# Local attention: VectorE's first sine half of the rotation placed between the maxima and the biases

**Profiler page.** One profiled execution on the slowest core, in us unless ns is written; L12 is line 12 of the kernel. 1 busy time (PEld: TensorE's weight loads), 2 busy tenths in 40 slices (PEclk: granted clock), 3 DMA queues, 4 the chain that ended last, 5 costly groups with the idle time before them and its releaser, 6 DMA issues.

```text
span 1155.5 us, 28201 instructions
## 1 busy us (share of the span) xinstructions
PE 1037.2 (90%) x8896; PEld 624.2 (54%) x8896; DVE 901.2 (78%) x1416; ACT 787.0 (68%) x2012; POOL 591.2 (51%) x541
## 2 busy tenths in 40 slices
PE   4899999999998969999999979986999999997995
PEld 2445455454553336666666665433666666666442
DVE  2658778778785687999999965656999999995785
ACT  3555665666665458999999974226999999996344
POOL 4001101011010377999999952118899999993222
PEclk9999999999999999999999999998999999998998
DMA  6000000000000011111111101010111111110001
GB/s 176 1 10 2 10 10 0 9 9 0 9 1 1 1 47 23 35 29 36 27 36 27 35 20 40 1 28 19 31 38 27 36 27 36 27 30 17 0 28 47
DMA packets 62066, 28.63 MB, mean 25 GB/s; under 512 B 41098, under 2 KB 52148, under 8 KB 62004
## 3 DMA queue, kind: packets, MB, share of 16 engines
q1 hardware_dynamic: 62004, 27.86, 11.3%
HBM read 8.82 MB, written 2.10 MB: 9 GB/s over the span
## 4 chain that ended last, share of the span: by engine, by line
PE 50%; issue 17%; DVE 16%; POOL 7%; ACT 4%; DMA 3%; SPq 1%; DVEq 1%; POOLq 1%; ACTq 0%
PE ps_b L1199 6%; PE ps_b L1347 6%; PE ps_a L412 5%; PE ps_a L391 4%; PE ps_a L415 4%; PE ps_a L402 4%; PE ps_b L1356 4%; PE ps_b L1269 3%; DVE b_ss L1534 3%; PE ps_b L1253 3%; PE ps_b L1294 3%; POOL b_qk L1134 3%; DVE a_nmax L712 3%; PE ps_a L378 2%; DVE b_rc L1527 2%
## 5 line engine op out<-in xcount | busy, mean ns | idle before, releaser
L1443 ACT ACTIVATE b_probs<-ps_b,b_bias,b_rn 128x128 f32<-128x128 f32 x512 | 226.4, 465 | 19.1 <-DVE b_bias L1548 19.1
L712 DVE TENSOR_REDUCE a_nmax<-ps_a 128x2 fp32r<-128x1024 f32 x128 | 156.1, 1219 | 83.6 <-PE ps_a L391 69.1
L600 ACT ACTIVATE a_probs<-ps_a 128x512 f32<-128x512 f32 x256 | 145.0, 601 | 98.3 <-PE ps_a L402 97.1
L1115 POOL TENSOR_TENSOR b_rn<-b_rn,b_mhalf 128x16 f32<-128x16 f32 x64 | 187.2, 2925 | 0.7 <-POOL b_rn L1110 0.7
L1560 DVE TENSOR_TENSOR b_probs<-b_probs,b_rden 128x512 f32<-128x512 f32 x128 | 145.4, 1175 | 2.2
L282 POOL TENSOR_TENSOR a_og<-a_outs,a_rden 128x512 f32<-128x512 f32 x16 | 20.4, 1277 | 245.1 <-DVE a_rden L759 245.1
L1199 PE MATMUL ps_b<-b_wqkv,b_hT 128*128 128x512 f32 x256 | 127.1, 621 | 5.4 <-DVE b_rs L1529 5.4
L1121 POOL TENSOR_TENSOR b_qk<-b_rc,b_rs 128x512 f32<-128x512 f32 x64 | 81.4, 1272 | 64.4 <-DVE b_rs L1529 64.3
L402 PE MATMUL ps_a<-a_qT,a_kT 97*128 97x512 f32 x256 | 108.6, 465 | 4.1 <-ACT a_probs L600 3.2
L1443 ACT ACTIVATION_READ_ACCUMULATOR b_probs<-ps_b,b_bias,b_rn 128x1 f32 x512 | 108.3, 211 | 0.0
L1127 POOL TENSOR_TENSOR b_qk<-b_rc,b_rs 128x512 f32<-128x512 f32 x64 | 107.0, 1672 | 0.0
(11 more groups left out here) (122 smaller groups left out, 2259.8 us busy)
## 6 DMA issues: line engine op xcount, KB each, us to landing
b_vmix<-b_v SPq DMA_DIRECT2D x128, 128.0 KB, 2.3
a_qT<-a_nmax SPq DMA_DIRECT2D x256, 0.5 KB, 2.0
a_xstage<-in_x SPq DMA_DIRECT2D x8, 256.0 KB, 2.8
out_x<-xtok SPq DMA_DIRECT2D x8, 256.0 KB, 2.3
b_wqkv<-in_wqkv SPq DMA_DIRECT2D x2, 768.0 KB, 5.9
c_w<-in_w SPq DMA_DIRECT2D x2, 341.0 KB
b_xpos<-in_xpos SPq DMA_DIRECT2D x1, 512.0 KB, 7.3
b_wo<-in_lwo SPq DMA_DIRECT2D x2, 256.0 KB, 5.9
```

The lines of the kernel that those rows point to most:

```text
L600: act.activation(probs[:, h // G, h % G, t, :], ps[:, ST_BANK + i % NST, :], ACT.Exp, scale=SM_SCALE).then_inc(exp_ready.sem, 1)
L712: dve.tensor_reduce(nmax[:, h, 2 * half:2 * half + 2], ps[:, S_BANK:S_BANK + 2, :], AX_X, ALU.max, negate=True).then_inc(max_ready.sem, 1)
L1115: pool.tensor_tensor(rn[:, t, :], rn[:, t, :], mhalf[:], ALU.pow).then_inc(rn_link.sem, 1)
L1443: act.activation(probs[:, t % 2, e, :], ps[:, S_BANK + r, a * P:(a + 1) * P], ACT.Exp, scale=rn[:, t, h:h + 1], bias=bias[:, t % 2, e:e + ...
```

**Starting point.**

- median of three runs: 1159.63 us (1157.68 to 1161.04)
- the profiled execution: 1157.34 us
- its span: 1155.5 us
- PE busy: 1037.2 us (90%)
- DVE busy: 901.2 us (78%)
- ACT busy: 787.0 us (68%)
- POOL busy: 591.2 us (51%)
- DVE biases, line 1548: x64, first at 415.5 us, last at 1052.6 us
- DVE sine half, line 1528: x64, 681 ns median

**Computes.**

```
q = l2norm(q) * qs;  k = l2norm(k) * ksc
q = q * cos * scale + rotate_half(q) * sin * scale
k = k * cos / scale + rotate_half(k) * sin / scale
sim = einsum('bhwid,bhwjd->bhwij', bq, bk)      # windows of 64, keys of this and the last window
sim = where(mask, -max, sim)
attn = softmax(sim, axis=-1)
out = einsum('bhwij,bhwjd->bhwid', attn, bv)
```

**Patch.** The rotation takes a list of its parts. The product for the first half of the columns with sines ("low") is issued between the maxima and the biases; the product with cosines ("whole") and the other half ("high") stay at the end of the step. The three still count on one semaphore, and the two waits ahead of the rotation stand ahead of each of its two places.

```diff
-        def rotate(n, t):
+        def rotate(n, t, *parts):
...
             dve.wait_ge(sq_ready.sem, sq_ready.tile(n, t, 1))
             dve.wait_ge(k_link.sem, k_link.tile(n, t - 2, 1))
-            dve.tensor_tensor(c, x, cos, ALU.mult).then_inc(rot_ready.sem, 1)
-            dve.tensor_tensor(s[:, :, :, 0:hd], x[:, :, :, hd:LD], sin[:, :, :, 0:hd], ALU.mult).then_inc(rot_ready.sem, 1)
-            dve.tensor_tensor(s[:, :, :, hd:LD], x[:, :, :, 0:hd], sin[:, :, :, hd:LD], ALU.mult).then_inc(rot_ready.sem, 1)
+            for part in parts:
+                if part == "low":
+                    dve.tensor_tensor(s[:, :, :, 0:hd], x[:, :, :, hd:LD], sin[:, :, :, 0:hd], ALU.mult).then_inc(rot_ready.sem, 1)
+                elif part == "high":
+                    dve.tensor_tensor(s[:, :, :, hd:LD], x[:, :, :, 0:hd], sin[:, :, :, hd:LD], ALU.mult).then_inc(rot_ready.sem, 1)
+                else:
+                    dve.tensor_tensor(c, x, cos, ALU.mult).then_inc(rot_ready.sem, 1)
...
             if there(MAX_LAG):
                 maxima(*back(n, t, MAX_LAG))
+            if there(ROT_LAG):
+                rotate(*back(n, t, ROT_LAG), "low")
+            if there(MAX_LAG):
                 biases(*back(n, t, MAX_LAG))
             if there(OUT_LAG):
                 on, ot = back(n, t, OUT_LAG)
                 add_x(on, b + (t - OUT_LAG) // TT, ot)
             if there(ROT_LAG):
-                rotate(*back(n, t, ROT_LAG))
+                rotate(*back(n, t, ROT_LAG), "whole", "high")
```

**Estimate beforehand.** The prediction took VectorE to bound the local attention's steady steps, its wait for its own maxima costing 12.9 us over 48 steps. Some 11.5 us would come back: 1159.6 - 11.5 is 1148 us, range 1144 to 1158.

**After the run.** Faster: a run takes 1.5% less time than it did.

The kernel after takes 1142.62 us (median of six runs, 1139.74 to 1143.19) against 1159.08 us for the kernel before in the same runs: a ratio of 0.9851, with a 95% interval of 0.9835 to 0.9867. That is 16.5 us faster, some five microseconds more than forecast, and outside the forecast range of 1144 to 1158 us.

A forecast was written before the change was run, and what follows sets the result against it.

The forecast's parts named there:

- VectorE's wait of 0.28 us between maxima and biases: Local attention's steady steps: VectorE waits for its own maxima before forming biases; most of the 0.28 us was to go.
- the biases come later by some 0.3 us: On ScalarE's side: behind the moved half product the biases would start at about 609.42 instead of 609.10, 0.32 us later.
- ScalarE's slack of 0.59 us: Time between the end of ScalarE's last exponential (612.94) and the start of the reciprocals that need it (613.53).
- this slack is just used up: Later biases take 0.32 us, the removed wait 0.28 us, together 0.60 us of slack; little or no new wait appears.
- VectorE bounds the kernel: Local attention's steady steps: VectorE's instructions run almost gapless, the 0.28 us wait its only marked idle time; it paces GpSimd and TensorE.
- 11.5 of 12.9 us over 48 steps: VectorE's wait for its maxima comes 48 times and costs 12.9 us; some 11.5 us were expected back.
- the other 16 tiles: Tiles near the ends of the two layers, said to wait for other engines and give nothing.
- held back 1.4 us in all: Of the 12.9 us of VectorE's wait only some 11.5 us were expected to come back.

**Why the prediction fell short.**

**What it had right.** It said that the change is faster, that VectorE's wait of 0.28 us between maxima and biases goes, that the biases come later by some 0.3 us at a cost in ScalarE's slack of 0.59 us, and that this slack is just used up. After the change the wait is gone, the biases come 0.24 us later, and the reciprocals start right behind the last exponential, on average 0.10 us later in their step than before. A kernel with a product nearly twice as long in the same place ran at 1175.76 us, with a wait of 0.74 us at the reciprocals: the slack was read rightly to within about 0.1 us.

**The step that failed: "VectorE bounds the kernel", with its own wait as the only thing to gain.** The forecast took the gain to be that one wait, 11.5 of 12.9 us over 48 steps, with nothing at the other 16 tiles: 1148 us. Measured were 16.5 us and 1142.62 us. With the wait alone taken away (biases formed from the maxima of the tile before) the kernel took 1157.2 us, a ratio of 0.9994 (0.9982 to 1.0006): VectorE only waited 0.48 us at the next instruction instead, for TensorE's output projection. The forecast had not asked what comes due just behind the wait. In the kernel before, the projection ends at 609.22 us and the addition that reads it starts at 609.42 us, 0.15 us behind the end of the bias; that small delay was all that could be seen of it:

```profile
608.16 1.06 PE L1294 MATMUL ps_b<-b_oT,b_wo 128*128 128x128 f32 x8
...
609.42 0.61 DVE L1567 TENSOR_TENSOR xs<-ps_b,xs 64x128 f32 x2
```

The trace of the kernel before held this test already. The 48 waits belong to the 48 steps of the program's loop: there the bias starts 1.43 to 1.51 us behind the maxima's start, and two or three register and wait instructions of VectorE's own queue (lines 1544 and 1546, for example at 608.86, 608.95 and 609.04 us) stand between the maxima's end and the bias. The sixteen other tiles lie ahead of the loop and behind it; nothing stands between the two there, and the bias starts 1.25 or 1.26 us behind the maxima's start. The forecast had put the missing wait down to other engines. Three of these tiles in each layer belong to the full steps, and their steps take 8.33 to 8.52 us all the same, since the addition waits there 0.29 to 0.47 us for TensorE:

```profile
464.71 1.21 DVE L1539 TENSOR_REDUCE b_nmax<-ps_b 128x8 f32<-128x1024 f32 x1
...
465.95 0.17 DVE L1548 TENSOR_TENSOR b_bias<-b_nmax,b_rn 128x8 f32<-128x8 f32 x1
...
466.47 0.61 DVE L1567 TENSOR_TENSOR xs<-ps_b,xs 64x128 f32<-64x128 f32 x2 [0.35 <-PE ps_b L1294]
```

**The main cause.** Two limits stood within about 0.1 us of each other. One is VectorE's own order with its wait: 8.30 us a step, measured with the half product moved behind the biases, where the addition no longer waits for TensorE. The other is a ring of about 8.4 us a step: residual addition, rotation, TensorE's projection, scores and output projection, and the addition again. It closes directly within one step, and over GpSimd's keys within two (16.8 us in the chain of waits of the kernel before). With one operation of GpSimd left out, which shortened its way by 0.13 us, the step stayed at 8.405 us: the direct way alone holds it. A half product ahead of the addition is out of the ring's stretch between the addition and the rotation's end; a half product between maxima and biases also fills VectorE's wait. The change does both, because the place is both. Each alone gave little: the wait removed, 0.016 us a step; the half product ahead of the addition but behind the biases, 0.118 us (1150.87 us). Both together, without the delay of the biases, gave 0.322 us (1139.49 us), and the change itself 0.285 us.

That the pair gives more than twice the sum is what shows two limits rather than one. What is left fits the way over GpSimd with one half product less: (16.8 - 0.60) / 2 = 8.1 us a step, an estimate from the chain of waits before, where 8.10 us were measured with both edits and 8.13 us with the change. That GpSimd's additions merely met VectorE's divisions less often is not the cause: the two divisions take 2.31 us a step before and after.

**The size.** The steady steps gave 52 x 0.28 = 14.5 us, where the forecast had 11.5 us. VectorE's stretch from the maxima to the addition, the half product not counted, fell from 1.77 to 1.39 us in the second layer: 0.31 us at the bias, and 0.07 us at the addition, which the forecast did not have. Over 52 steps that is about 20 us. Of it 0.10 us a step, some 5 us, went back at the reciprocals, where the forecast had held back 1.4 us in all. The stretches outside the steady steps gave 2.3 us, where the forecast had none: in the second layer the last tile's maxima waited 2.06 us for scores before and 0.89 us after, and the first layer's first and last steps took 0.9 us back. What changed each of them was not followed further.

**A rule beside it.** The Trainium skill, page Perfetto Trace Analysis, section Optimization Strategy, advises to find the gaps on the engine one is improving and the semaphore that each waits on. By that rule VectorE's wait for the maxima was the thing to remove. The trace agrees that the gap stands there, 0.28 us behind the maxima in 48 steps, but removing just it moved the time by 0.06%; the gap had to be filled with work taken from behind the next wait.

**What to carry to other kernels.**

Before a wait is priced, take it away on paper and look for what the next instruction on that engine would then wait for: a bracket shows only the wait that ended last, and a producer that ended 0.2 us ahead of its reader is a second limit. Work taken from behind that reader and put ahead of it paid twice here, for it filled the gap and shortened the loop that the reader is part of. The chain of waits, which here passed neither the maxima nor the biases, tells of such a loop before any change is made; so do steps that lack the wait and are no shorter.

**What the runs showed of the hardware.**

The two divisions of a step, which are of the same shape, took 0.71 and 1.76 us in a steady step of the kernel before, though nothing is recorded between them. This is the row of line 1560 in that stretch (min, median and max in ns):

```profile
L1560 DVE TENSOR_TENSOR b_probs<-b_probs,b_rden x2: 708/1233/1758, 605.3 to 605.9; 128x512 f32<-128x512 f32 x2
```

GpSimd's addition of keys, which starts 0.1 us behind the first division, took 1.73 us, and the equal addition of queries ahead of it 1.27 us. The pair of divisions took 1.29 us at the end of the second layer, where GpSimd adds nothing. So each delays the other, by about 1.1 us of VectorE's time a step. With GpSimd's clamp of the squared norms left out, a copy on GpSimd that moved ahead into the second division grew from 0.29 to 0.75 us, and the saving was mostly lost. The Trainium skill, page SBUF — State Buffer, section SBUF: two separate sides, says that VectorE operations with two SBUF inputs and GpSimd operations take a shared pair of ports as an exclusive lock. The trace agrees: whichever starts first keeps its time. In the kernel after there are steps in which GpSimd's addition starts 0.06 us ahead of the first division, and there it takes 1.27 us and that division 1.75 us (from the timeline of POOL and that of DVE):

```profile
529.13 1.27 POOL L1127 TENSOR_TENSOR b_qk<-b_rc,b_rs 128x512 f32<-128x512 f32 x1
```

```profile
529.19 1.75 DVE L1565 TENSOR_TENSOR b_probs<-b_probs,b_rden 128x512 f32<-128x512 f32 x1
```
